# An expert stage split into two passes over disjoint tokens, the first woven into the end of the routing

**Profile.** The page is one execution under the profiler, slowest core; times in us unless marked ns, Lnnn a source line. Parts: engine busy times, 40 slices in busy tenths (PEclk is TensorE's granted clock), DMA queues, the critical chain, the costliest instruction groups (busy, mean ns, idle before and its releaser), DMA issues.

```text
span 374.7 us, 8428 instructions
## 1 busy us (share of the span) xinstructions
PE 250.5 (67%) x2763; PEld 215.0 (57%) x2763; DVE 224.8 (60%) x842; ACT 159.7 (43%) x349; POOL 163.6 (44%) x205
## 2 busy tenths in 40 slices
PE   4840448799993988967964100898889888888200
PEld 4740326578883866756853100887878787778200
DVE  3687465699955887969578542444545444344136
ACT  3331256465752666755754100344444434444200
POOL 0131468811110775467268753154545464555400
PEclk9955569999998899999898555699999999999855
DMA  6950000000000021011011213222222222220098
GB/s 130 418 225 1 2 0 10 0 3 1 30 21 2 29 72 43 24 57 48 18 58 51 64 50 90 62 76 71 71 71 72 64 77 60 70 59 30 14 276 270
DMA packets 29154, 26.13 MB, mean 70 GB/s; under 512 B 7729, under 2 KB 26726, under 8 KB 28728
## 3 DMA queue, kind: packets, MB, share of 16 engines
q1 hardware_dynamic: 20896, 15.53, 14.1%
q0 software_dynamic: 3680, 6.88, 5.8%
q10 hardware_dynamic: 4536, 3.18, 2.9%
HBM read 14.57 MB, written 9.63 MB: 65 GB/s over the span
## 4 chain that ended last, share of the span: by engine, by line
PE 40%; DVE 18%; issue 17%; ACT 7%; POOL 5%; DMA 5%; another core or an unknown queue 4%; DVEq 3%; SPq 0%; ACTq 0%; POOLq 0%
PE ps L1143 7%; PE ps L992 6%; PE ps L990 6%; PE ps L991 4%; PE ps L1097 3%; PE ps L1159 3%; PE ps L1200 3%; PE ps L1198 2%; PE ps L1199 2%; POOL xbuf L411 2%; DMA probT<-ybuf 2%; DVE nmax L765 2%; DVE xeT L952 2%; ACT xTh L568 1%
## 5 line engine op out<-in xcount | busy, mean ns | idle before, releaser
L433 POOL DMA_INDIRECT ybuf<-yb,xin x59 | 57.9, 982 | 66.8 <-ACT yb L573 50.1
L957 DVE SCALAR_TENSOR_TENSOR xTl<-ps,xTh 128x512 f16<-128x512 f32 x59 | 40.8, 691 | 41.0 <-ACT xTh L568 26.4
L568 ACT ACTIVATE xTh<-ps 128x512 f16<-128x512 f32 x59 | 35.1, 595 | 55.1 <-PE ps L992 52.9
L1143 PE MATMUL ps<-v,probT 128*128 128x128 f32 x392 | 53.0, 289 | 2.6 <-DVE h L833 1.8
L990 PE MATMUL ps<-xeT,wall 128*128 128x128 f16 x236 | 44.6, 225 | 9.8 <-DVE xeT L952 7.8
L1143 PEld LDWEIGHTS ps<-v,probT 128*128 128x128 f32 x392 | 48.0, 199 | 5.0 <-DVE h L833 2.2
L991 PE MATMUL ps<-xeT,wall 128*128 128x128 f16 x236 | 44.4, 224 | 0.4 <-issue 0.4
L1198 PE MATMUL ps<-wall,xTh 128*128 x236 | 43.6, 221 | 1.6 <-issue 1.6
L992 PE MATMUL ps<-xeT,wall 128*128 128x128 f16 x236 | 44.4, 224 | 0.0
L1199 PE MATMUL ps<-wall,xTl 128*128 x236 | 43.4, 220 | 1.2 <-issue 1.2
L1200 PE MATMUL ps<-wall,xTh 128*128 x236 | 43.4, 220 | 0.9 <-issue 0.9
(11 more groups left out here) (222 smaller groups left out, 638.9 us busy)
## 6 DMA issues: line engine op xcount, KB each, us to landing
wall<-in_w SPq DMA_DIRECT2D x2, 2048.0 KB, 9.9
xin<-xbuf SPq DMA_DIRECT2D x59, 65.0 KB
rowB<-in_w SPq DMA_DIRECT2D x1, 1792.0 KB, 16.0
ybuf<-yb,xin POOLq DMA_INDIRECT x59, 2.3
rowB<-rowA SPq DMA_DIRECT2D x4, 192.0 KB, 2.4
prob<-ybuf SPq DMA_DIRECT2D x2, 384.0 KB, 6.5
yTh<-ybuf SPq DMA_DIRECT2D x2, 384.0 KB, 8.4
probT<-ybuf ACTq DMA_DIRECT2D x2, 384.0 KB, 9.2
```

The costliest lines, as they stand in the source:

```text
L433: pool.indirect_dma_start(ybuf, bass.IndirectOffsetOnAxis(ap=xin[:, n % RING, ROW - 1:ROW].bitcast(I32), axis=0), yb[:, n % RING, :], None ...
L568: nc.scalar.activation(huh[:, n % HR, :], ps[:, n % 4, :], ACT.Relu).then_inc(huh_ready, 1)
L957: own.scalar_tensor_tensor(hul[:, n % HR, :], ps[:, n % 4, :], 0.0, huh[:, n % HR, :], ALU.max, ALU.subtract).then_inc(hul_ready, 1)
L1143: last = mm(ps[:, 6, 0:P], probT[:, u, i * P:(i + 1) * P], v32[:, b * T + i, :], start=(i == 0), stop=(i == T - 1))
```

**Starting point.**

| what | before |
|---|---|
| median of 3 runs | 375.19 us |
| the profiled execution's own time | 376.53 us |
| its span in the profile | 374.7 us |
| TensorE busy with matmuls | 250.5 us (67%) |
| VectorE busy | 224.8 us (60%) |
| ScalarE busy | 159.7 us (43%) |
| GpSimd busy | 163.6 us (44%) |
| mean granted clock of TensorE, share of full | 0.863 |

**Task.**

```python
z = einsum('bnl,ld->bnd', x[:, idx], W) + b           # 4 x 832 tokens, D = 128
h = clip_to_ball(tanh(|u|) * u / |u|),  u = z * tanh(scale)
x1 = layernorm(h)
q, k, v = (ifft(fft(x1) * filter_i).real for i in (q, k, v))
h = h + softmax(q @ k.T / sqrt(128)) @ v              # attention within one batch row
x2 = layernorm(h)
probs = softmax(x2 @ W_router)                        # 8 experts
top-2 experts per token, their weights normalised to sum 1
h = h + sum over the 2 experts e:  weight * (relu(x2 @ W1[e] + b1[e]) @ W2[e] + b2[e])   # hidden 512
```

**Patch.** Tokens are split by batch row: rows 0 to 2 (tiles 0 to 20) form pass 0, row 3 (tiles 21 to 27) pass 1. Each pass has its own `xbuf`, `ybuf`, slot bases, counts, table and pads. Pass 0 has 46 expert steps, pass 1 has 20; together 66 instead of 59. The count, the table and the pads of pass 0 are done in loop step 29 (`T0 - 1`), and expert steps 0 to 5 are put behind the routing work of loop steps 30 to 35. The last 14 dispatches go between the scatters of pass 0; the count of pass 1 follows expert step 10, its table is made in VectorE's steps 12 to 19, a stage at a time, and its pads are stored at steps 24 to 31. The results of pass 0 are loaded by ScalarE's queue at step 50, added from step 56 on, and stored by SyncE; behind the last step only batch row 3 is left.

With it go some smaller things. A partition now holds six neighbouring tokens of a batch row instead of tokens 128 apart, so the loads and stores of results are longer runs of memory. The products of the up matmul go through three PSUM banks instead of four, and the output of the down matmul through one bank until step 15, as the routing still needs the others. The results of the short tiles have a buffer of their own.

```diff
-R = B * N + S
-NS = (2 * B * N + E * (S - 1)) // S
+FIRST = B - 1
+FAST = FIRST * T
+NROW = (FIRST * N, N)
+R = tuple(n + S for n in NROW)
+NSQ = tuple((2 * n + E * (S - 1)) // S for n in NROW)
+NSA, NSB = NSQ
+NS = NSA + NSB
...
+        T0 = FAST + TAIL + 3
+        DOWN2 = 16
...
             def load_rows(n):
+                q = pass_of(n)
+                if n == BEGIN[q]:
+                    sp.wait_ge(table_ready, q + 1)
+                    sp.wait_ge(pads_stored[q], 16 * (E + 1))
+                    sp.wait_ge(dispatched[q], 16 * 2 * (FAST, NT - FAST)[q])
...
             for n in range(NS):
+                if n == 4:
+                    copy_rows(NGR - 1)
+                e = n - 24
+                if 0 <= e < E:
+                    if e == 0:
+                        sp.wait_ge(cnt_ready, 2)
+                    store_pads(sp, 1, (e,))
                 load_rows(n)
-            results(sp, 0)
+            store_last(sp, 0)
+            for i in range(NPA):
+                store_piece(sp, i)
+            all_back(sp, NS)
+            load_piece(sp, NPA)
+            store_last(sp, 1)
+            store_piece(sp, NPA)
...
-            while todo:
+            while todo and todo[0][1] < FAST:
                 dispatch()
...
             for n in range(NS):
+                for _ in range(4 if n in (0, 2) else n % 2 if n > 2 else 0):
+                    if todo:
+                        dispatch()
                 give_back(n)
...
+            def expert_step(n):                      # ScalarE
+                if n == 0:
+                    high(0)
+                    high(1)
+                if n + 2 < NS:
+                    high(n + 2)
+                weigh(n)
+                if n == NSA + 4:
+                    all_back(act, NSA)
+                    load_last(act, 0)
+                    for i in range(NPA):
+                        load_piece(act, i)
...
+            def expert_step(n):                      # VectorE
...
+                if n + 3 < NS:
+                    take_rows(n + 3)
+                if n + 2 < NS:
+                    low(n + 2)
+                if 0 <= n - 12 < 8:
+                    table(1, n - 12)
...
+                if n >= NSA + 10 and left:
+                    add_result(*left.pop(0))
...
+                if t == T0 - 1:                      # VectorE, in the loop over t
+                    for stage in range(8):
+                        table(0, stage)
...
+                if t >= T0:
+                    expert_step(t - T0)
...
             def down(n, e):
-                if n >= 2:
-                    pe.wait_ge(y_ready, n - 1)
+                if n >= 1:
+                    pe.wait_ge(y_ready, n if n <= DOWN2 else n - 1)
...
+                if t == T0 - 1:                      # TensorE, in the loop over t
+                    pe.wait_ge(o_used, NT)
+                    pe.wait_ge(slot_ready, GA)
+                    mm(ps[:, 6, 0:E], ones[:], seen[:, GA, :], start=True, stop=True).then_inc(cnt_mm, 1)
+                if t >= T0:
+                    expert_step(t - T0)
+            for n in range(NSTEP - T0, NS):
+                expert_step(n)
```

More of the change, by code:

```diff
@@ L38 @@
 S = P
-R = B * N + S
-DUMMY = E * R
+FIRST = B - 1
+FAST = FIRST * T
 ROW = P + 2
-NS = (2 * B * N + E * (S - 1)) // S
+NROW = (FIRST * N, N)
+R = tuple(n + S for n in NROW)
+DUMMY = tuple(E * r for r in R)
+NSQ = tuple((2 * n + E * (S - 1)) // S for n in NROW)
+NSA, NSB = NSQ
+NS = NSA + NSB
+BEGIN = (0, NSA)
 RING = 12
@@ L52 @@
 NGR = len(GROUPS)
-NW = -(-NS // PACK)
-NSP = NW * PACK
+GA = [z for _, z in GROUPS].index(FAST) + 1
+NWQ = tuple(-(-n // PACK) for n in NSQ)
+NSP = max(NWQ) * PACK
 W_MAX, W_SCALE, W_SPLIT0 = 9, 10, 11
@@ new lines, in build, with pass_of, before, store_pad @@
+        T0 = FAST + TAIL + 3
+        DOWN2 = 16
+        def pass_of(n):
+            return int(n >= NSA)
+        def before(g):
+            return g + int(g >= GA)
+        def store_pad(eng, q, row0):
+            eng.dma_start(xbuf[q][row0, :], pad_row[:]).then_inc(pads_stored[q], 16)
+        def store_pads(eng, q, experts):
+            for e in experts:
+                row = eng.value_load(tab_pad[0:1, q, e:e + 1], min_val=0, max_val=DUMMY[q] - S)
+                store_pad(eng, q, bass.ds(row, S))
@@ new lines, in all_back, with by_token, load_last @@
+        def all_back(eng, end):
+            for r in range(RING):
+                eng.wait_ge(yb_free[r], 16 * len(range(r, end, RING)))
+        def by_token(q):
+            return ybuf[q].rearrange("(b n k) d -> b n (k d)", b=len(range(B)[batches[q]]), k=2)
+        def load_last(eng, q):
+            eng.dma_start(y_last[0:LAST, batches[q], :, :].rearrange("p b k d -> p b (k d)"),
+                          by_token(q)[:, N - LAST:N, :].rearrange("b p d -> p b d")).then_inc(last_in[q], 16)
@@ L297, in _ @@
+            for g in range(NGR - 1):
+                copy_rows(g)
             sp.wait_ge(cnt_ready, 1)
-            for e in range(E // 2):
-                row = sp.value_load(tab_pad[0:1, e:e + 1], min_val=0, max_val=DUMMY - S)
-                store_pad(sp, bass.ds(row, S))
+            store_pads(sp, 0, range(E // 2))
             def load_rows(n):
-                row = sp.value_load(tab_row[0:1, n:n + 1], min_val=0, max_val=DUMMY)
+                q = pass_of(n)
[3 more added lines that the diff above has]
+                    sp.wait_ge(dispatched[q], 16 * 2 * (FAST, NT - FAST)[q])
+                at = n - BEGIN[q]
+                row = sp.value_load(tab_row[0:1, q, at:at + 1], min_val=0, max_val=DUMMY[q])
@@ L320, in _ @@
+            store_piece(sp, NPA)
+            sp.wait_ge(st_out, 16 * (len(PIECES) + 2))
         @block.gpsimd
@@ L367, in _ @@
             pool.memset(pad_row[:], 0.0)
-            pool.memset(slot[:], 2 * DUMMY)
+            pool.memset(slot[:], 2 * DUMMY[0])
             for k in range(PACK):
@@ L410, in dispatch @@
                 v = LAST if t % T == T - 1 else P
+                q = int(t >= FAST)
                 pool.indirect_dma_start(
-                    xbuf, bass.IndirectOffsetOnAxis(ap=slot[0:v, k, t:t + 1], axis=0), rows[k][0:v, t, :], None,
-                    bounds_check=DUMMY - 1, oob_is_err=False).then_inc(dispatched, 16)
+                    xbuf[q], bass.IndirectOffsetOnAxis(ap=slot[0:v, k, t:t + 1], axis=0), rows[k][0:v, t, :], None,
+                    bounds_check=DUMMY[q] - 1, oob_is_err=False).then_inc(dispatched[q], 16)
             for t in range(NT):
@@ L555, in _ @@
                     nc.scalar.activation(w_hi[k], raw[k], ACT.Copy, scale=sc2[:, c:c + 1]).then_inc(wh_ready, 1)
[L558 to L583, removed]
+                if t == T0 - 1:
+                    act.wait_ge(pad_const, 1)
+                    act.wait_ge(cnt_ready, 1)
+                    store_pads(act, 0, range(E // 2, E))
+                if t >= T0:
+                    expert_step(t - T0)
+            for n in range(NSTEP - T0, NS):
+                expert_step(n)
+            all_back(act, NS)
+            load_last(act, 1)
+            load_piece(act, NPA + 1)
+            store_piece(act, NPA + 1)
         @block.vector
@@ L779, in tiles_of, with table @@
                 return [(P, a, z - 1), (LAST, z - 1, z)]
+            def table(q, stage):
+                ns, nw, at = NSQ[q], NWQ[q], slice(0, NWQ[q] * PACK)
+                n_e = [P, nw * PACK, E]
+                past_, pastn_, ej_, sj_, stepno_, step_ = (
+                    a[:, at] for a in (past, pastn, ej, sj, stepno, step_e))
+                if stage == 0:
+                    dve.wait_ge(cnt_mm, q + 1)
+                    cnt = ps[:, 6 + q, 0:E]
+                    own.tensor_scalar(cnti[:], cnt, float(S - 1), None, ALU.add)
+                    own.tensor_tensor(tab_pad[:, q, :], cnt, ebase[:, q, :], ALU.add)
+                    dve.drain().then_inc(cnt_ready, 1)
+                    own.tensor_scalar(ntli[:], cnti[:], S.bit_length() - 1, None, ALU.logical_shift_right)
+                if stage == 1:
+                    own.tensor_copy(ntl[:], ntli[:])
+                    dve.drain()
+                    own.tensor_tensor_scan(cum[:], one8[:], ntl[:], 0.0, ALU.mult, ALU.add)
+                if stage == 2:
+                    own.tensor_tensor(past_, cum[:].unsqueeze(1).broadcast_to(n_e),
+                                      stepno_.unsqueeze(2).broadcast_to(n_e), ALU.is_le)
+                if stage == 3:
+                    own.reduce_sum(ej_, past_, AX)
+                    own.tensor_tensor(pastn_, past_, ntl[:].unsqueeze(1).broadcast_to(n_e), ALU.mult)
+                if stage == 4:
+                    own.reduce_sum(sj_, pastn_, AX)
+                    own.tensor_scalar(step_, ej_, float(E - 1), None, ALU.min)
+                if stage == 5:
+                    own.tensor_tensor(packed[:, 0:nw, :], step_.rearrange("p (a k) -> p a k", k=PACK),
```

(136 more changed lines are left out.)

241 lines of the change are left out of this document (88 added, 153 removed).

**After the run.** Change in run time: +4.5%.

The change makes the kernel slower: the ratio of its time to that of the kernel before is 1.0447, with a 95% interval of 1.0369 to 1.0526. Its median is 395.59 us over 10 runs (389.31 to 400.5); the kernel before, run again beside it, has 377.28 us over 10 runs (373.59 to 384.83). Every ratio in this document leaves out disturbed runs, while the medians are of all runs, so the two need not agree. The profile shown here is of an execution with 396.65 us and a span of 394.8 us.

What follows compares the result with a forecast made beforehand. The prediction took the kernel to be bound by order, not by an engine: experts wait for the last token's slot. Its terms, -19 + 13 + 9 + 2 - 8 = -3 us, gave 372 us, between 362 and 381.

Steps and rivals of the forecast that it cites:

- The early start: At the start of the experts: first up matmul at about 215 us instead of 234.13 us, 19 us earlier.
- The woven steps: Expert steps 0 to 5, waiting in turn with routing: 3 to 4 us each, about 9 us over plain ones.
- Seven more steps: In the expert steps: seven added to the kernel, 1.86 us each, cost 13 us.
- The stalls: In the expert steps: ScalarE's issuing of seven loads, second table and VectorE's added sums may cost another 2 us.
- The ending: Behind the last weighing: with a quarter of the data, load 4 us and adds 3, about 8 to 9 less.
- The way to the other side: Woven steps at twice the estimate, TensorE at half clock, lists waiting in turn: 382 us; chance of slower 0.25.

**Why the prediction was wrong.**

The prediction was 372 us, between 362 and 381, from the sum -19 + 13 + 9 + 2 - 8: an earlier start, seven more steps, woven steps that take longer, stalls by extra work in the lists, and a shorter ending. Measured are 395.59 us. The main cause of the loss is the weaving, above all the 14 dispatches that it puts among the scatters. With the expert steps put back behind the routing and all dispatches ahead of the first scatter, but the two passes and their 66 steps kept, the kernel took 379.0 us, about 1.2% more than the kernel before, where the whole change takes 4.5% more. The early start was real, but the first expert steps gave back more than it gained: from the weighing of step 0 to that of step 16 (a step's result is weighed by ScalarE) it took 55.9 us instead of 31.0.

- **The missing term: the 14 dispatches.** The change moves the last dispatches (indirect DMAs issued by GpSimd) in among the scatters, and the sum of the prediction has no term for them. This is the step that failed. With them moved on to steps 17 to 30, the first 16 steps took 41.2 us instead of 55.9, and steps 17 to 31 took 48.3 us instead of 27.7. So they cost 14.7 us where the change has them. With 14 such dispatches added to steps 17 to 30 of the kernel before and nothing else, it took 403.32 us instead of 377.08. The cost has two parts: of the 11.8 us that steps 5 to 16 of the change lose, 3.8 us are matmuls that took longer at a granted clock of 0.83 instead of 1.00, and the rest is pauses of TensorE (7.1 us waiting for ScalarE's weighing, 3.8 us with no named wait; 2.8 us of pauses in all in the kernel before). With a second output bank from step 6 on the wait for the weighing was gone, but the time stayed (394.55 us), so that wait is not the limit by itself.
- **The early start, -19 us, was 17 to 18.** Over three kernels that weave (the change, the change with two output banks, the change with its dispatches moved on) the first up matmul stands at 222.4 us on average and the first weighing at 227.6 us. Over the kernel before and four variants of it that alter only its expert steps they stand at 239.3 and 245.1 us, 16.9 and 17.5 us later. The single pair of profiles shows only 11.9 and 13.6 us. Its two executions differ already ahead of the first expert step: GpSimd's last inverse root of the routing starts at 210.92 us in the changed kernel and at 206.24 us before, with the granted clock at 0.79 to 0.87 from 160 to 190 us in the former and at 0.84 to 1.00 in the latter.
- **The woven steps, 9 us more than plain ones, held once the dispatches are gone.** They were to take 3 to 4 us each. From the weighing of step 0 to that of step 5 it took 22.0 us in the change, 17.9 us with the dispatches moved away and 8.9 us in the kernel before; so 9.0 us are the weaving, among it a wait of 2.9 us for the one row load that stands behind the last row copy.
- **Seven more steps, 13 us, held.** The kernel before with 66 steps took 389.86 us instead of 379.62, ratio 1.0343, which is 10 to 13 us.
- **The stalls, 2 us, were 1 to 5.** From step 16 to the last weighing the change takes 97.1 us and the kernel before 79.0; 13.2 of the difference are the seven steps at 1.88 us, and 4.9 remain. With two output banks 1.6 us remain, and with the weaving taken back 1.2 us. One place can be seen: ScalarE issues the loads of the first results, and a relu of the steps comes 3.90 us late behind them, as its row in the timeline of the changed kernel shows. The other two kernels have the same pause (3.88 and 3.68 us), so it does not lengthen the steps by its full length, and what else makes up the 4.9 us is not shown.

```profile
353.33 0.94 ACTq L286 DMA_DIRECT2D yTh<-ybuf  x2
354.32 0.60 ACT L584 ACTIVATE xTh<-ps 128x512 f16<-128x512 f32 x1 [3.90 <-issue]
```

- **The ending, -8 us, held.** From the last weighing to the end it takes 394.8 - 380.7 = 14.1 us instead of 374.7 - 351.35 = 23.4 us. The weighing at 349.90 us, which the prediction took for the last, is that of the last step but one; the last starts at 351.35 us. The terms of the sum stay as they are.
- **The way to the other side was named right only in part.** It was said to be TensorE at half clock and the lists waiting for each other in the woven steps, at twice the estimate. The woven steps took 4.4 us each, and 3.6 us with the dispatches moved away. The clock was lower there (0.71, and 0.81 without the dispatches), but in steps 5 to 16, which are no longer woven, its 0.83 went with the dispatches: it was 1.00 in the same steps once they were moved. The lists did wait for each other at one place that was not foreseen: from 244.5 to 249.9 us a dispatch stood in GpSimd's list waiting for its slots from VectorE, with the scatters of steps 3 and 4 behind it.

The account with the runs in place of the guesses: -17.5 for the start, +24.9 for steps 0 to 16 (14.7 by the dispatches, the rest by the weaving and the single output bank, which cost 0.6 us in these steps when it was put into the kernel before), +18.1 from there to the last weighing, -9.3 for the ending. That is +16.2 us; the measured ratio on 377.28 us is 16.9 us. The closeness is in part luck, as the start is an average over several profiles and the other terms come from one pair; with that pair's own 13.6 us the sum is 20.1 us, the difference of its two spans.

A sign of the dispatches' price stands in the trace of the kernel before, whose timeline at the end of the routing has these rows (in brackets the idle time before and what ended it; "issue" means that the trace names no wait):

```profile
213.35 0.98 POOL L411 DMA_INDIRECT xbuf<-rowB,slot  x1 [0.30 <-issue]
...
214.26 0.21 DVE L841 TENSOR_TENSOR m<-iota,ixf 128x48 f32<-128x48 f32 x1 [0.96 <-issue]
214.64 0.98 POOL L411 DMA_INDIRECT xbuf<-rowA,slot  x1 [0.30 <-issue]
...
217.82 0.21 DVE L846 TENSOR_TENSOR q<-m,posb 128x48 f32<-128x48 f32 x1 [0.92 <-issue]
...
219.22 0.17 DVE L872 TENSOR_TENSOR rowB<-gate,rowA 128x3 f32<-128x3 f32 x1 [1.10 <-issue]
```

GpSimd dispatches without a pause there, and VectorE's small operations, which from 196 to 205 us mostly start within 0.3 us of each other, follow idle times of up to 1.1 us with no named wait. In the kernel before this falls into the stretch in which TensorE does next to nothing. The change put the same kind of string of DMAs beside the busiest stretch of TensorE.

**What to carry to other kernels.**

An engine with idle time is not a free place: what is moved to it must also be priced by what it does to the engines beside it, and where the trace already has the same work beside other engines, the idle time marked "issue" there is a sign of the price. Here 14 indirect DMAs of 1 us each cost 14.7 us among the first steps of the change and 20.7 us among plain steps of the kernel before. When work is overlapped, an early start is worth only what the following steps do not give back, so compare the time from the first step to a later one, not the start alone. And a split that adds steps should be tried first without the weaving: here the split alone cost about 1%.

**What the runs showed of the hardware.**

Beside strings of indirect DMAs on GpSimd, other engines pause with no named wait. In the changed kernel, steps 6 and 7 (timeline of GpSimd and TensorE), the first row is the dispatch that waited 5.37 us for its slots from VectorE; the results of steps 3 and 4 had been weighed by 247.7 us, but their scatters stood behind it, and so a string of seven DMAs formed:

```profile
249.89 0.98 POOL L465 DMA_INDIRECT xbuf<-rowA,slot  x1 [5.37 <-DVEq L1038]
...
253.75 0.98 POOL L465 DMA_INDIRECT xbuf<-rowB,slot  x1 [0.30 <-issue]
...
255.03 0.98 POOL L488 DMA_INDIRECT ybuf<-yb,xin  x1 [0.30 <-issue]
...
256.32 0.98 POOL L488 DMA_INDIRECT ybuf<-yb,xin  x1 [0.30 <-issue]
...
257.10 0.22 PE L1102 MATMUL ps<-xeT,wall 128*128 128x128 f16 x1 [1.17 <-issue]
...
257.61 0.98 POOL L465 DMA_INDIRECT xbuf<-rowA,slot  x1 [0.30 <-issue]
258.53 0.29 PE L1101 MATMUL ps<-xeT,wall 128*128 128x128 f16 x1 [1.16 <-issue]
```

With 14 dispatches added to the kernel before, TensorE had 20 gaps of this kind of more than 0.5 us between the starts of two matmuls in 47 us, the longest 1.4 us; in the 110 us of plain steps of the kernel before, where scatters mostly come in pairs with a pause behind them, there were 12, none above 0.75 us. GpSimd's busy time alone does not bring them: with subtractions between the scatters in place of the added dispatches, TensorE had one such gap in 31.7 us, of 0.52 us, and a granted clock of 1.00.

Through what the engines are held up stays open; no run here takes it apart. Two things can be said from the rows. The DMA engines were not full: in the 47 us with the added dispatches the two kinds of DMA took 13.4% and 11.4% of their time. The Trainium skill (DMA: Bandwidth & Descriptors, section "Issuing engines are not separate DMA queues") says that DMAs of all issuing engines run on the same 16 DMA engines and interleave; the shares of this trace, averages over the 47 us, leave room for that, so a lack of bandwidth is not a likely explanation. And there were more pauses than blocks of instructions loaded: 20 pauses against 4 packets of the two instruction queues, about 16 KB each. The Trainium skill (Runtime: NRT & Kernel Launch, section "Instruction fetch mechanics") gives blocks of 16 KiB that the sequencer fetches ahead by its own DMA queue; the packets of the trace agree in size, and one wait per block would make 4 pauses, not 20.
